# Rebuilding how the first block of a two-layer graph kernel is loaded, split and ordered

**Profile.** How to read it: one execution, slowest core, us unless ns; L and a number is a source line. 1 busy time by engine, 2 the same in 40 slices (tenths; PEclk the granted TensorE clock), 3 DMA queues, 4 the chain that set the end, 5 groups by cost and what they waited for, 6 DMA issues and landing times.

```text
span 749.4 us, 10808 instructions
## 1 busy us (share of the span) xinstructions
PE 706.0 (94%) x3186; PEld 572.8 (76%) x3186; DVE 557.1 (74%) x736; ACT 383.6 (51%) x493; POOL 255.6 (34%) x213
## 2 busy tenths in 40 slices
PE   3987999999999999999999999999789889999997
PEld 2766888788778878877887887788578668888885
DVE  6899565865666586566658656665999789999996
ACT  5746632543363254336325433632575457777774
POOL 3265007503900750390075039007635920000000
PEclk9999999999999999999999999999999999999999
DMA  9928452545154254515425451583489689999960
GB/s 294 357 89 327 153 167 79 164 137 174 56 174 168 78 163 142 171 56 178 162 79 163 141 172 56 173 300 115 169 272 364 210 294 409 403 381 391 380 260 28
DMA packets 53523, 150.81 MB, mean 201 GB/s; under 512 B 5072, under 2 KB 17392, under 8 KB 53376
## 3 DMA queue, kind: packets, MB, share of 16 engines
q1 hardware_dynamic: 51984, 145.77, 55.8%
q0 software_dynamic: 1520, 4.81, 1.7%
HBM read 144.27 MB, written 6.29 MB: 201 GB/s over the span
## 4 chain that ended last, share of the span: by engine, by line
PE 76%; DVE 13%; issue 4%; ACT 3%; POOL 3%; DMA 1%; DVEq 0%; POOLq 0%; SPq 0%; ACTq 0%
PE bank L827 24%; PE bank L829 24%; PE bank L828 23%; DVE adj_lo L608 6%; DVE normed L655 2%; POOL psums L401 2%; PE bank L872 2%; ACT adj_hi L438 1%; DVE act_lo L664 1%; PE bank L869 1%; PE bank L870 1%; DMA adj_raw<-adj_t 1%; POOL psums L397 1%; ACT normed L510 1%; DVE prod L694 1%
## 5 line engine op out<-in xcount | busy, mean ns | idle before, releaser
L608 DVE TENSOR_TENSOR adj_lo<-adj_raw,adj_hi 128x1024 fp32r<-128x1024 f32 x208 | 283.8, 1388 | 46.2 <-ACT adj_hi L438 41.8
L438 ACT ACTIVATE adj_hi<-adj_raw 128x1024 fp32r<-128x1024 f32 x160 | 169.1, 1061 | 171.3 <-PE bank L829 164.4
L827 PE MATMUL bank<-adj_hi,h_hi 128*128 128x512 f32 x512 | 205.2, 401 | 10.9 <-DVE adj_lo L608 6.5
L829 PE MATMUL bank<-adj_hi,h_lo 128*128 128x512 f32 x512 | 202.0, 394 | 0.0
L828 PE MATMUL bank<-adj_lo,h_hi 128*128 128x512 f32 x512 | 201.4, 393 | 0.0
L694 DVE TENSOR_TENSOR prod<-bank,node 128x512 f32<-128x512 f32 x128 | 85.0, 689 | 63.8 <-PE bank L829 60.2
L827 PEld LDWEIGHTS bank<-adj_hi,h_hi 128*128 128x128 f32 x512 | 97.1, 190 | 37.5 <-DVE h_lo L784 5.7
L827 PE MATMUL bank<-adj_hi,x_hi 128*128 128x512 f32 x256 | 102.9, 402 | 19.2 <-POOL x_lo L359 11.6
L829 PEld LDWEIGHTS bank<-adj_hi,h_lo 128*128 128x128 f32 x512 | 96.8, 189 | 21.4
L828 PEld LDWEIGHTS bank<-adj_lo,h_hi 128*128 128x128 f32 x512 | 97.2, 190 | 19.6
L401 POOL TENSOR_TENSOR psums<-psums,prod 128x512 f32<-128x512 f32 x64 | 103.6, 1619 | 5.5
(11 more groups left out here) (98 smaller groups left out, 793.5 us busy)
## 6 DMA issues: line engine op xcount, KB each, us to landing
adj_raw<-adj_t SPq DMA_DIRECT2D x208, 512.0 KB, 4.2
more_raw<-adj_t SPq DMA_DIRECT2D x48, 512.0 KB, 6.0
y<-x SPq DMA_DIRECT2D x8, 256.0 KB, 8.0
prod<-x SPq DMA_DIRECT2D x8, 256.0 KB, 9.1
x_kept<-x_new POOLq DMA_DIRECT2D x8, 256.0 KB, 2.3
node_b_kept<-node_b_new POOLq DMA_DIRECT2D x8, 256.0 KB, 3.0
x<-x_kept SPq DMA_DIRECT2D x8, 256.0 KB, 3.9
node_b<-node_b_kept SPq DMA_DIRECT2D x8, 256.0 KB, 5.0
```

Of the source, the lines that this page charges most:

```text
L438: nc.scalar.activation(adj_hi[:, c % RING, :], adj_raw[:, c % RAW_RING, :], ACT.Copy).then_inc(hi_ready, 1)
L608: nc.vector.tensor_tensor(adj_lo[:, c % RING, :], adj_raw[:, c % RAW_RING, :] if raw is None else raw, adj_hi[:, c % RING, :].bitcast(F32) ...
L827: nc.tensor.matmul(acc, hi, right_hi, start=start, stop=False)
L829: return nc.tensor.matmul(acc, lo, right_hi, start=False, stop=stop)
```

**Starting point.**

- median of 3 executions: 750.79 us (750.55 to 751.87)
- span of the profiled execution: 749.4 us
- PE busy: 706.0 us (94%)
- DVE busy: 557.1 us (74%)
- ACT busy: 383.6 us (51%)
- POOL busy: 255.6 us (34%)
- DVE adj_lo (L608), mean of 208: 1388 ns
- PE waits for DVE act_lo (L872 <- L664), whole span: 5.7 us in 7 waits
- DMA, mean over the span: 201 GB/s

**Computes.**

```python
h = relu(layernorm(x))                       # x: 4096 x 128
def conv(v, eps, W, b):                      # three square layers after the graph sum
    av = adj @ v                             # 4096 x 4096 times 4096 x 128
    t = av + (1 + eps) * av
    for i in range(3):
        t = relu(t @ W[i].T + b[i])
    return t
x = x + concat(conv(h, eps1, W1, b1), conv(x2, eps2, W2, b2)) @ Wm.T + bm
h = relu(layernorm(x))
node = h @ V1                                # 4096 x 16
hw = einsum('nc,kcf->nkf', h, V2)            # V2: 16 x 128 x 128, the "pair weights"
y = einsum('nk,nkf->nf', node, hw)
x = x + relu(adj @ y + node @ b)
```

**Modification.** x and x2 are stored by partition on the host, so that each partition reads whole runs of its rows. The first x2 group and the first two x groups are loaded by ScalarE's queue, beside SyncE's, which now begins with the first adjacency chunk. TensorE takes four chunks' products with x2, then the same chunks' products with h, and from there on two and two. ScalarE normalizes groups 0 to 3 and 5, VectorE 4, 6 and 7 (before: ScalarE 1 to 4, VectorE 0, 5, 6 and 7). bm is no longer added during the first block but one block ahead in each turn of GpSimd's loop. The pair weights come in four pieces into idle buffers during the first block and are split there. The small weights move from GpSimd's queue to SyncE's.

```diff
-    x_tiles = x.rearrange("(t p) d -> p t d", p=P)
-    x2_tiles = x2.rearrange("(t p) d -> p t d", p=P)
+    X2_RING = QUARTERS - 1
+    ACT_NORMALIZES = (0, 1, 2, 3, 5)
+        square_raw = act_f32[:].rearrange("p b n -> p (b n)")
+        pair_raw = [x0_new[:].rearrange("p t d -> p (t d)"), node_b_new[:].rearrange("p t d -> p (t d)"),
+                    psums[:].rearrange("p k f -> p (k f)"), x2_raw[:, X2_RING, :]]
+        X_LOADS = (range(0, 1), range(1, 2), range(2, 4), range(4, BLOCKS))
...
@@ block.sync
-            load_x(0)
-            load_x(1)
             load_chunk(0, 0)
-            load_x2(0)
             load_chunk(0, 1)
+            next_x2(1)
             load_chunk(0, 2)
-            load_x2(1)
-            load_x(2)
-            load_x(3)
             load_chunk(0, 3)
+            load_x(sp, 2)
+            next_x2(2)
             load_chunk(0, 4)
...
+                if c % 2 == 0:
+                    n = (c - RAW_RING) // 2
+                    sp.dma_start(pair_raw[n], pair_w[:, n * BLOCK:(n + 1) * BLOCK]).then_inc(pair_in[n], 16)
-            sp.wait_ge(x2_lo_ready, BLOCKS)
-            sp.dma_start(prod[:].rearrange("p q k f -> p (q k f)"), pair_w).then_inc(pair_in, 16)
@@ block.gpsimd
+            for g in range(BLOCKS):
+                x2_lo_part(g)
+                if g >= 5:
+                    pair_lo_part(g - 5)
+            pair_lo_part(QUARTERS - 1)
+            pool.wait_ge(pair_lo_ready, QUARTERS)
+            pool.wait_ge(rows_in, 16)
+            pool.wait_ge(normed_ready, BLOCKS)
+            add_bm(0)
...
             with pool.Fori(0, BLOCKS - 1) as b:
+                add_bm(b + 1)
                 keep_and_sum(b)
@@ block.scalar
+            load_x2(sc, 0)
+            load_x(sc, 0)
+            load_x(sc, 1)
...
+            work = plan([(1, lambda: root(0, batch_tiles(0))), (1, lambda: x2_hi_part(1)),
+                         (2, lambda: normed_h_hi(0)), (3, lambda: normed_h_hi(1)),
+                         (3, lambda: x2_hi_part(2)), (4, lambda: root(1, batch_tiles(1))),
+                         (4, lambda: normed_h_hi(2)), (5, lambda: x2_hi_part(3)),
+                         (6, lambda: normed_h_hi(3)), (6, lambda: root(2, batch_tiles(2))),
+                         (7, lambda: x2_hi_part(4)), (7, square_hi_part), (8, lambda: normed_h_hi(4)),
+                         (9, lambda: x2_hi_part(5)), (9, lambda: pair_hi_part(0)), (10, lambda: normed_h_hi(5)),
+                         (11, lambda: x2_hi_part(6)), (11, lambda: pair_hi_part(1)), (12, lambda: normed_h_hi(6)),
+                         (13, lambda: x2_hi_part(7)), (13, lambda: pair_hi_part(2)), (14, lambda: normed_h_hi(7)),
+                         (15, lambda: pair_hi_part(3)), (15, aux_hi_part)])
+            x2_hi_part(0)
@@ block.vector
+            work = plan([(0, lambda: x_halves(1)), (0, lambda: x_moments(0)), (1, lambda: x_scale(0)),
...
+                         (7, lambda: normalize_x(4)), (8, lambda: h_lo_part(4)), (9, square_lo_part),
+                         (10, lambda: h_lo_part(5)), (11, lambda: normalize_x(6)), (12, lambda: h_lo_part(6)),
+                         (13, lambda: normalize_x(7)), (14, lambda: h_lo_part(7)), (14, eps_plus_2),
+                         (15, aux_lo_part)])
-            ve.wait_ge(bm_added, BLOCKS)
+            ve.wait_ge(pair_lo_ready, QUARTERS)
@@ block.tensor
-            first_block_x2(0)
-            first_block_x2(1)
-            first_block_h(0)
-            first_block_h(1)
-            for c in range(2, CHUNKS - 1):
-                first_block_x2(c)
-                first_block_h(c)
+            for chunks in [range(RING)] + [range(c, c + 2) for c in range(RING, CHUNKS - 2, 2)]:
+                for c in chunks:
+                    first_block_x2(c)
+                for c in chunks:
+                    first_block_h(c)
```

More of the change, by code:

```diff
@@ L53, in two_layer_graph_kernel @@
 def two_layer_graph_kernel(nc, x, adj_t, x2, square_w, small_w, basis_w, row_w, pair_w, out):
-    N = x.shape[0]
+    N = x.shape[1] * P
     NODE_TILES = N // P
@@ L179, in two_layer_graph_kernel @@
         chunk_used = sem("chunk_used")
-        x_in = [sem(f"x_in{g}") for g in range(BLOCKS)]
-        x2_in = [sem(f"x2_in{n}") for n in range(QUARTERS)]
+        x_in = [sem(f"x_in{n}") for n in range(4)]
+        x2_in = [sem(f"x2_in{n}") for n in range(X2_RING)]
         square_in = sem("square_in")
@@ L185, in two_layer_graph_kernel @@
         rows_in = sem("rows_in")
-        pair_in = sem("pair_in")
+        pair_in = [sem(f"pair_in{n}") for n in range(QUARTERS)]
         consts = sem("consts")
@@ L230, in two_layer_graph_kernel, with load_x, load_x2 @@
         out_stored = [sem(f"out_stored{n}") for n in range(2)]
+        X_LOADS = (range(0, 1), range(1, 2), range(2, 4), range(4, BLOCKS))
+        X_LOAD_OF = [n for n, groups in enumerate(X_LOADS) for _ in groups]
+        def load_x(queue, n):
+            tiles = slice(X_LOADS[n][0] * TILES, (X_LOADS[n][-1] + 1) * TILES)
+            queue.dma_start(y[:, tiles, :], x[:, tiles, :]).then_inc(x_in[n], 16)
+        def load_x2(queue, g):
+            slot = g % X2_RING
+            queue.dma_start(x2_raw[:, slot, :].rearrange("p (t d) -> p t d", t=TILES),
+                            x2[:, tiles_of(g), :]).then_inc(x2_in[slot], 16)
         block = ctx.enter_context(nc.Block())
@@ L243, in slot_free, with next_x2 @@
                 sp.wait_ge(lo_ready, blk * CHUNKS + c - RAW_RING + 1)
[L245 to L254, removed]
-            load_x(0)
-            load_x(1)
+            def next_x2(g):
+                if g >= X2_RING:
+                    sp.wait_ge(x2_lo_ready, g - X2_RING + 1)
+                load_x2(sp, g)
             load_chunk(0, 0)
-            load_x2(0)
             load_chunk(0, 1)
+            next_x2(1)
             load_chunk(0, 2)
-            load_x2(1)
-            load_x(2)
-            load_x(3)
             load_chunk(0, 3)
+            load_x(sp, 2)
+            next_x2(2)
             load_chunk(0, 4)
-            load_x2(2)
             load_chunk(0, 5)
[L269 to L274, removed]
+            next_x2(3)
+            load_x(sp, 3)
+            load_chunk(0, 6)
+            load_chunk(0, 7)
+            next_x2(4)
+            sp.dma_start(square_raw, square_w).then_inc(square_in, 16)
+            sp.dma_start(small[:], small_w).then_inc(small_in, 16)
+            sp.dma_start(basis[:], basis_w).then_inc(basis_in, 16)
+            for c in range(RAW_RING, CHUNKS):
+                slot_free(0, c)
                 load_chunk(0, c)
                 if c % 2 == 1 and c // 2 + 1 < BLOCKS:
-                    load_x2(c // 2 + 1)
-            sp.wait_ge(x2_lo_ready, BLOCKS)
-            sp.dma_start(prod[:].rearrange("p q k f -> p (q k f)"), pair_w).then_inc(pair_in, 16)
+                    next_x2(c // 2 + 1)
+                if c % 2 == 0:
+                    n = (c - RAW_RING) // 2
+                    sp.dma_start(pair_raw[n], pair_w[:, n * BLOCK:(n + 1) * BLOCK]).then_inc(pair_in[n], 16)
             with sp.Fori(0, BLOCKS - 1) as b:
@@ L348, in _ @@
                                     pattern=[[-1, P]], channel_multiplier=1).then_inc(consts, 1)
[L350 to L356, removed]
+            pool.dma_start(rows[:], row_w.rearrange("(o e) -> o e", o=1).to_broadcast([P, D + BRANCHES])
+                           ).then_inc(rows_in, 16)
@@ L357, in _, with x2_lo_part @@
+            def x2_lo_part(g):
                 pool.wait_ge(x2_hi_ready, g + 1)
-                slot = x2_raw[:, g % QUARTERS, :].rearrange("p (t d) -> p t d", t=TILES)
+                slot = x2_raw[:, g % X2_RING, :].rearrange("p (t d) -> p t d", t=TILES)
                 nc.gpsimd.tensor_tensor(x2_lo[:, tiles_of(g), :], slot, x2_hi[:, tiles_of(g), :].bitcast(F32),
                                         ALU.subtract).then_inc(x2_lo_ready, 1)
[L361 to L375, removed]
+            def pair_lo_part(n):
                 cols = slice(n * BLOCK, (n + 1) * BLOCK)
                 pool.wait_ge(pair_hi_ready, n + 1)
-                nc.gpsimd.tensor_tensor(pair_lo[:, cols], prod[:, n, :, :].rearrange("p k f -> p (k f)"),
-                                        pair_hi[:, cols].bitcast(F32), ALU.subtract).then_inc(pair_lo_ready, 1)
+                nc.gpsimd.tensor_tensor(pair_lo[:, cols], pair_raw[n], pair_hi[:, cols].bitcast(F32),
+                                        ALU.subtract).then_inc(pair_lo_ready, 1)
@@ new lines, in add_bm @@
+            def add_bm(b):
+                bm = rows[:, 0:D].rearrange("p (o d) -> p o d", o=1).to_broadcast([P, TILES, D])
+                t = bass.ds(b * TILES, TILES)
+                nc.gpsimd.tensor_tensor(y[:, t, :], y[:, t, :], bm, ALU.add).then_inc(bm_added, 1)
+            for g in range(BLOCKS):
[4 more added lines that the diff above has]
+            pool.wait_ge(pair_lo_ready, QUARTERS)
@@ L497, in x2_hi_part @@
             def x2_hi_part(g):
```

(54 more changed lines are left out.)

**Forecast.** Block 0 was taken as 42.7 us of TensorE products plus waits for VectorE's late adj_lo, later blocks as bound by TensorE. Gains of 3, some 4 and 1 to 2 us, about 8, less about 1 for bm, gave 743.5 us, range 740 to 748.

**Effect.** Run time went up by 0.61%.

The changed kernel takes 756.33 us (median of 4 executions, 754.77 to 756.82), the kernel before 751.18 us beside it (750.55 to 751.87). The ratio is 1.0061 with a 95% interval of 1.0045 to 1.0078: slower by 5.2 us, where 743.5 us were forecast.

The account below looks back on a forecast made before the run.

Parts of the forecast that it names:

- The start: Block 0's start: the first chunk, issued first, lands near 5 us instead of 8, TensorE starts near 8; 3 us gained.
- VectorE's normalizing: First block: giving group 0 to ScalarE and losing bm as neighbour takes some 4 us off VectorE's queue, passing to TensorE.
- One wait less and the clock held: TensorE in the first block: one wait less, and the clock held after it, gives 1 to 2 us more.
- bm: GpSimd's loop: 1.25 us of addition in each of seven blocks, beside VectorE's act_lo, costs about 1 us in all.
- The rival named in the prediction: bm delays act_lo's 7 waits, 9 us; last pair weights' wait eats the start's gain: 752.5 us; chance of slower 0.07.

**Why the prediction was wrong.**

**Two things failed: the gains did not come, and TensorE's new order had no price.** The prediction took block 0, the first 512 target nodes, as 42.7 us of products behind VectorE's late low parts of the adjacency. It summed an earlier start, less normalizing beside GpSimd, and one wait less to a gain of 8 us, less 1 us for bm. The kernel became 5.2 us slower instead. TensorE's new order, four chunks with x2 before any with h and then two and two, had no term of its own; at most it stands behind the 1 to 2 us for one wait less. That is the step that failed, and the order is the main cause of the measured loss. With the old order put back alone, the changed kernel takes 751.8 us instead of 756.3 (ratio 1.0008 to the kernel before, interval 0.9994 to 1.0022). With the new order put alone into the kernel before, it takes 755.8 us, ratio 1.0057, against 1.0061 for the whole change. The order explains 4.5 of the 12.8 us between forecast and measurement. The other 8 are mostly gains that did not come: the next parts take them one by one. With the old order, x's loads and statistics first, and the bm additions in the loop cut to one feature, the kernel takes 750.9 us against 751.35 for the kernel before, so the rest of the change gains nothing clear of the noise.

**How the order costs.** With the order alone put into the kernel before, it acts in two ways. A slot of the four-chunk ring comes free only with h's products, so with the x2 lead ScalarE waited 3.57 us to split chunk 4, and the last low part that TensorE waits for came 1.9 us later. And in a pair of chunks, h's six products of the first stand behind x2's of the second. When the second chunk's low part is late, they are left undone while TensorE idles, and six more matmuls, 1.3 us, remain after the last wait. The two make the 3.2 us by which block 1 began later (73.52 us instead of 70.37). The other 1.6 us of that run's trace are a stretch at the low clock in block 7, whose link to the order is not shown. In the changed kernel only the second way is seen. Its low parts come within 0.4 us of where they come with the old order, but the wait at chunk 7 is 3.97 us instead of 1.23, and after it 114 matmuls remain instead of 108, the first at 0.43 us each instead of 0.23. Block 1 begins at 73.1 us against 70.6. The x2 lead did fill the earlier wait for h's low part (4.82 us in the old order), but TensorE resumes at chunk 7 at 43.2 us with the new order and at 42.8 with the old: a head start before a later wait for the same adj_lo is given back at that wait. The order is thus worth 2.5 us in block 0. The other 2.2 us of the trace are two later blocks of 66.7 us instead of 65.6, of which the bm part below tells.

**The start: 3 us forecast, 0.1 measured.** The step was that the first chunk, issued first, lands near 5 us and TensorE starts near 8. The chunk was early by 1.5 us (its high part begun at 6.45 us instead of 7.98). But x, issued on ScalarE's queue at 1.3 us beside SyncE's loads, landed at 9.38 us, where VectorE began on it at 3.76 us before, and VectorE's list has x's statistics ahead of the first low part. TensorE started at 11.43 us. With x's loads and statistics first again, x was there at 4.3 us, the chunk's high part came at 9.9 and TensorE started at 12.3: both must land, and in these kernels issuing one first made the other late. In the trace x's late landing costs more than the start shows: with x first again, block 1 began 2.0 us earlier (71.1 us instead of 73.1), though the median, 755.6 us, is only 0.75 us lower, inside the spread of the executions.

**VectorE's normalizing: 4 us forecast, 7.9 measured, and none of it passed on.** The step was that what leaves VectorE's list passes to TensorE. Its normalizing fell from 14.1 us (1.11, 3.92, 4.04 and 5.07) to 6.3 (1.11, 2.07 and 3.09). But its listed idle time up to 72 us rose from 8.4 to 16.8 us, 8.3 of that for x and 6.8 for high parts that stood in ScalarE's list behind normalizations and a root, which themselves waited for VectorE. So chunk 7's low part started at 41.92 us instead of 32.83, and the last one of block 0 at 65.76 instead of 62.95. Neither x's landing nor TensorE's order makes chunk 7 so late: with x first again it started at 41.10 us, with the old order at 41.50. That leaves the two engines' new lists of work, with group 0 and its wait now in ScalarE's list; no run put these back alone. The lighter list of VectorE shows only behind that: the wait of 4.07 us for chunk 13 is gone, but TensorE comes there later anyway.

**One wait less and the clock held: the other way.** The waits after the start grew from 7.6 to 8.9 us. After the wait that ends at 43.2 us the matmuls start 0.43 us apart from 43.80 to 48.92 us, with a granted clock of 0.66 in the stretch from 40 to 50 us (0.83 in the kernel before); 0.43 us for 512 columns is the 1.2 GHz level. The page "TensorE: Matmul & The Clock Gate" of the Trainium skill, section "Wait — 56ns, not 53.3ns?", gives 426.7 ns from start to start at 512 columns while cold, and the trace agrees; for the full clock it gives 215.7 ns. Here the trace has 230, and the measured figure holds for this kernel.

**bm: 1 us forecast, 3.05 measured.** The mechanism was right, the term was too small. It was priced as 1.25 us of GpSimd in each of seven blocks, of which about 1 us in all was charged, with no reason given for the rest. With the seven additions cut to a single feature the changed kernel took 753.3 us instead of 756.3. The cost comes in steps: where the addition runs beside the second act_lo (VectorE's low part of a small layer's input), TensorE waits twice for act_lo, and the block takes 66.7 us instead of 65.6; two blocks of the profiled execution did, and none with the additions cut. The page "SBUF — State Buffer" of the Trainium skill, section "Who interferes with whom", says that a VectorE instruction with two SBUF inputs contends with a GpSimd instruction that reads SBUF. The trace agrees: two act_lo took 2.63 us beside GpSimd's last sum and the addition, single ones without GpSimd 0.69. The rival named in the prediction, bm meeting act_lo in every block for 9 us, was the right mechanism at a third of its size.

**The parts do not add.** The order (4.5 us when put back) and bm (3.05 us when cut) come to more than the 5.2 us lost. With the old order the profiled execution had no long block, although its bm additions were whole. How often the addition meets act_lo depends on where the engines stand to each other; that the old order prevents it is not shown, since with the start put back as well one program took from 749.7 to 755.1 us.

**What to carry to other kernels.**

When the order of products is changed, go through each wait of the consumer and ask which ready work stands behind it and which buffer slots stay taken meanwhile; a head start gained before a later wait for the same supply is lost at that wait. Work taken off the limiting engine counts only if its inputs come in time: check the first operation in its list, and those in the lists of the engines that feed it. A small operation moved into a loop beside another engine's critical one can cost a step per turn, in some executions and not in others, so look at the length of each turn in the trace and not only at the sum.

**What the runs showed of the hardware.**

The same program, with no difference but its execution, took 749.7 to 755.1 us in four executions when the bm addition could meet act_lo, and 750.2 to 752.1 us in ten executions when it was cut to one feature. The clock differs between traces too: after the same two waits (1.73 and 1.25 us) one trace has a granted clock of 1.00 over the next 10 us and another 0.69, which costs 13 matmuls there. A GpSimd addition beside VectorE lengthens both: two act_lo took 2.63 us instead of twice 0.69, and the last sum of a tile (L393) took 0.46 us at 135.1 us and 1.22 us at 405.3 us, beside VectorE's subtractions. With two queues issuing at once, the first 256 KB of x landed 8.0 us after its issue.
